# Attention scores of the second half of the queries: one float32 product per head in place of three products on high and low parts

**Profiler page.** How to read it: one execution, slowest core, us unless ns; L and a number is a source line. 1 busy time by engine, 2 the same in 40 slices (tenths; PEclk the granted TensorE clock), 3 DMA queues, 4 the chain that set the end, 5 groups by cost and what they waited for, 6 DMA issues and landing times.

```text
span 1527.7 us, 30089 instructions
## 1 busy us (share of the span) xinstructions
PE 1500.7 (98%) x10112; PEld 1378.8 (90%) x10112; DVE 1316.0 (86%) x2661; ACT 699.8 (46%) x1894; POOL 487.6 (32%) x331
## 2 busy tenths in 40 slices
PE   6998999999999999999999999999999999999998
PEld 5888899999999999999999999999999999998887
DVE  6767999999999999999999999999999988889564
ACT  5664444444444444444444444444444444445441
POOL 0112333333333333333333333333333333332000
PEclk9999999999999999999999999999999999999999
DMA  6111111110011111111001111111110000000011
GB/s 238 52 47 40 35 34 34 35 34 20 32 35 34 34 34 34 34 34 34 29 22 34 34 34 34 34 34 34 34 34 20 32 18 17 17 9 1 14 45 52
DMA packets 25765, 55.81 MB, mean 37 GB/s; under 512 B 2704, under 2 KB 3472, under 8 KB 25744
## 3 DMA queue, kind: packets, MB, share of 16 engines
q1 hardware_dynamic: 25744, 55.53, 11.0%
HBM read 51.33 MB, written 4.19 MB: 36 GB/s over the span
## 4 chain that ended last, share of the span: by engine, by line
PE 96%; DVE 2%; ACT 1%; DMA 0%; issue 0%; POOL 0%; ACTq 0%
PE ps L287 28%; PE ps L288 28%; PE ps L289 28%; PE ps L460 4%; PE ps L389 4%; PE ps L453 2%; PE ps L295 1%; PE ps L446 1%; PE ps L342 0%; DVE pT_lo L730 0%; DVE bn L692 0%; DVE qT_lo L730 0%; DMA x<-x_in 0%; DVE rope_s L889 0%; DVE x L812 0%; DVE scales L737 0%
## 5 line engine op out<-in xcount | busy, mean ns | idle before, releaser
L1019 POOL TENSOR_TENSOR rope_c<-rope_c,rope_s 128x512 f32<-128x512 f32 x128 | 164.5, 1285 | 478.3 <-DVE rope_s L889 478.3
L287 PE MATMUL ps<-xs_hi,w_hi 128*128 128x256 f32 x1024 | 290.3, 284 | 0.0
L288 PE MATMUL ps<-xs_hi,w_lo 128*128 128x256 f32 x1024 | 290.3, 284 | 0.0
L289 PE MATMUL ps<-xs_lo,w_hi 128*128 128x256 f32 x1024 | 290.3, 283 | 0.0
L646 ACT ACTIVATE probs<-ps,nmax 128x128 f32<-128x128 f32 (+1 forms) x512 | 208.5, 424 | 73.4 <-DVE nmax L916 73.2
L287 PE MATMUL ps<-w_hi,oT_hi 128*128 (+2 forms) x576 | 233.8, 406 | 0.9 <-DVE oT_lo L730 0.9
L288 PE MATMUL ps<-w_hi,oT_lo 128*128 (+2 forms) x576 | 226.0, 392 | 0.0
L289 PE MATMUL ps<-w_lo,oT_hi 128*128 (+2 forms) x576 | 225.6, 392 | 0.0
L529 ACT ACTIVATE xs_hi<-xT 128x1024 fp32r (+1 forms) x64 | 68.1, 1064 | 302.1 <-PE ps L289 302.1
L287 PEld LDWEIGHTS ps<-xs_hi,w_hi 128*128 128x128 f32 x1024 | 197.3, 193 | 0.0
L288 PEld LDWEIGHTS ps<-xs_hi,w_lo 128*128 128x128 f32 x1024 | 197.2, 193 | 0.0
(11 more groups left out here) (101 smaller groups left out, 3375.9 us busy)
## 6 DMA issues: line engine op xcount, KB each, us to landing
codes<-w_codes SPq DMA_DIRECT2D x64, 320.0 KB
scales<-w_scales SPq DMA_DIRECT2D x64, 320.0 KB
out<-x SPq DMA_DIRECT2D x8, 512.0 KB, 2.8
x<-x_in SPq DMA_DIRECT2D x1, 2560.0 KB, 13.6
xT<-f_weights SPq DMA_DIRECT2D x7, 320.0 KB, 6.3
codes<-f_weights SPq DMA_DIRECT2D x7, 320.0 KB
x<-x_in SPq DMA_DIRECT2D x3, 512.0 KB, 4.9
cosq<-cos_q SPq DMA_DIRECT2D x1, 128.0 KB, 13.0
```

Of the source, the lines that this page charges most:

```text
L287: pe.matmul(ps, a_hi, b_hi, start=first, stop=False, skip_group_check=True)
L288: pe.matmul(ps, a_lo, b_hi, start=False, stop=False, skip_group_check=True)
L289: return pe.matmul(ps, a_hi, b_lo, start=False, stop=last, skip_group_check=True)
L1019: pool.tensor_tensor(q, q, rope_s[:, 2 * b:2 * b + 2, :], ALU.add).then_inc(rope_done[b], 1)
```

**Old kernel.**

| what | value |
|---|---|
| median of 3 runs | 1529.59 us (1529.53 to 1530.19) |
| span of the profiled execution | 1527.7 us |
| TensorE busy (PE) | 1500.7 us, 98% of the span |
| its weight loads (PEld) | 1378.8 us, 90% |
| VectorE busy (DVE) | 1316.0 us, 86% |
| ScalarE busy (ACT) | 699.8 us, 46% |
| GpSimd busy (POOL) | 487.6 us, 32% |
| share of TensorE in the chain that ended last | 96% |

**Task.**

```python
q = rope(h @ dequant(q_codes, q_scales))     # 32 heads of 128
k = rope(h @ dequant(k_codes, k_scales))     # 8 heads of 128, each used by 4 query heads
v = h @ dequant(v_codes, v_scales)
scores = einsum('bhqd,bhkd->bhqk', q, k) * HD ** -0.5 + causal_mask
attn = softmax(scores, axis=-1)
out = einsum('bhqk,bhkd->bhqd', attn, v)
x = x + out.transpose(0, 2, 1, 3).reshape(b, s, NH * HD) @ dequant(o_codes, o_scales)
```

**Modification.** The scores of the second 128 queries are made by one float32 product per head, on the second half of the rotated q (`rope_c`) and on k as it is copied from its transpose. The copy of k, `kT`, grows from 128 to 256 keys. The high and low parts of q and k are no longer made, and the waits for them are gone; the projection of the next k and v, and the copy of v, wait for the copy and the transpose of k in their place.

```diff
@@ buffers
-        qT1_hi = sb("qT1_hi", [P, 512], F32R)
-        qT1_lo = sb("qT1_lo", [P, 512], F32R)
-        kT = sb("kT", [P, P])
-        kT_hi = sb("kT_hi", [P, S], F32R)
-        kT_lo = sb("kT_lo", [P, S], F32R)
+        kT = sb("kT", [P, S])
@@ TensorE: scores(i, t)
                     for h in range(REP):
-                        mm = pe.matmul(s_ps[:, h * P:(h + 1) * P], rope_c[:, h, 0:P], kT[:, :],
+                        mm = pe.matmul(s_ps[:, h * P:(h + 1) * P], rope_c[:, h, 0:P], kT[:, 0:P],
                                        start=True, stop=True, skip_group_check=True)
                     mm.then_inc(s_done[0], 1)
                     return
-                pe.wait_ge(qtl_done, n)
-                pe.wait_ge(ktl_done, n)
                 need(pe, ptl_done[1], i)
                 need(pe, ptl_done[2], i)
                 for h in range(REP):
                     at = 512 + h * S
-                    mm = split_product(s_ps[:, at:at + S], [q[:, h * P:(h + 1) * P] for q in (qT1_hi, qT1_lo)],
-                                       (kT_hi[:, :], kT_lo[:, :]), True, True)
+                    mm = pe.matmul(s_ps[:, at:at + S], rope_c[:, h, P:S], kT[:, :],
+                                   start=True, stop=True, skip_group_check=True)
                 mm.then_inc(s_done[1], 1)
@@ TensorE: project_kv(j, slot)
-                need(pe, ktl_done, j)
+                need(pe, kt_copied, j)
                 need(pe, vl_done, j)
@@ ScalarE
             def k_copies(n):
                 act.wait_ge(kt_done, n)
-                split_hi(kT[:, :], kv_ps[:, 0:P], kt_copied)
-                split_hi(kT_hi[:, :].rearrange("p (t k) -> p t k", t=HALVES),
-                         kv_ps[:, :].rearrange("p (t k) -> p t k", t=HALVES)[:, :, 0:P], kth_done)
-
-            def q_hi(n):
-                act.wait_ge(rope_done[0], n)
-                act.wait_ge(rope_done[1], n)
-                split_hi(qT1_hi[:, :].rearrange("p (h t) -> p h t", h=REP), rope_c[:, :, P:S], qth_done)
+                split_hi(kT[:, :].rearrange("p (t k) -> p t k", t=HALVES),
+                         kv_ps[:, :].rearrange("p (t k) -> p t k", t=HALVES)[:, :, 0:P], kt_copied)
 
             def item(i, first=False, last=False, stage=True, prep=True):
                 n = value(act, i + 1)
                 need(act, o_done[1], i)
-                act.wait_ge(ktl_done, n)
+                act.wait_ge(kt_done, n)
...
                     k_copies(nj)
-                    q_hi(nj)
@@ VectorE
-            def qk_lo(j):
-                n = value(dve, j + 1)
-                dve.wait_ge(kth_done, n)
-                split_lo(kT_lo[:, :].rearrange("p (t k) -> p t k", t=HALVES),
-                         kv_ps[:, :].rearrange("p (t k) -> p t k", t=HALVES)[:, :, 0:P],
-                         kT_hi[:, :].rearrange("p (t k) -> p t k", t=HALVES), ktl_done)
-                dve.wait_ge(qth_done, n)
-                split_lo(qT1_lo[:, :].rearrange("p (h t) -> p h t", h=REP), rope_c[:, :, P:S],
-                         qT1_hi[:, :].rearrange("p (h t) -> p h t", h=REP), qtl_done)
...
                     accumulate(i - 1, 1)
-                if not last:
-                    qk_lo(i + 1)
                 out_lo(n, 0)
```

More of the change, by code:

```diff
@@ L179, in build @@
         ptl_done = [sem(f"ptl{k}_done") for k in range(3)]
-        qtl_done, ktl_done = sem("qtl_done"), sem("ktl_done")
         ol_done = [sem("ol0_done"), sem("ol1_done")]
@@ L186, in build @@
         pth_done = [sem(f"pth{k}_done") for k in range(3)]
-        qth_done, kt_copied, kth_done = sem("qth_done"), sem("kt_copied"), sem("kth_done")
+        kt_copied = sem("kt_copied")
         oh_done = [sem("oh0_done"), sem("oh1_done")]
@@ L671, in _ @@
             stage_hi(1)
-            q_hi(1)
             group_hi(PIECES)
@@ L980, in _ @@
             rope(0, 1)
-            qk_lo(0)
             item(0, first=True)
```

**Outcome.** New time over old: 1.0094, so slower.

The changed kernel takes 1543.79 us (four runs, 1543.56 to 1544.21) against 1529.56 us before: 14.2 us slower, ratio 1.0094 with a 95% interval of 1.0080 to 1.0107. The forecast was slower, 1552.5 us, with a range from 1546 to 1558; the side was right, the size was not.

The account below looks back on a forecast made before the run. TensorE, busy for all of a 600 us stretch, was taken to bound the kernel. Per item 1.8 - 1.43 = +0.36 us, times 64 items +23 us, gave 1552.5 us, between 1546 and 1558.

Parts of the forecast that it names:

- the float32 products cost TensorE more than the three split passes: Attention scores, per item: four float32 products take 1.8 us where twelve split products took 1.43, +0.36 us.
- the new waits open no gap: TensorE's new waits, on k's copy and q's rotation: first-half products wait for both already, so no new gap should open.
- The forecast's way to the other side: New float32 products: a pass paid mostly per instruction, 0.111 us; item saves 0.54 us, 1495 us; faster by over 0.2%: 0.04.
- the pass of 256 columns: New scores on TensorE: one float32 pass about as long as a 512-column split product, 0.23 us; eight take 1.75 to 1.83.
- 23 us for 64 items: Whole attention: +0.36 us per item on TensorE from the new products, times 64 items.
- what leaves VectorE and ScalarE ends no wait of TensorE, and brings nothing: Attention stage: dropping VectorE's subtractions for q (0.68 us) and k and two ScalarE copies ends no TensorE wait, gains nothing.

**Why the forecast had the side right and the size wrong.**

- **The main cause: the float32 products cost TensorE more than the three split passes, and TensorE has no idle time in an item.** Per item, four float32 products of 256 columns, eight pieces in the chain of waits, take 1.73 us where twelve float32r passes took 1.43. The period of an item went from 20.05 to 20.36 us with TensorE busy for all of a 600 us stretch both times, and 0.307 us times 64 items is 19.6 us. With the new products alone, and the high and low parts still made and waited for, the kernel took 1549.3 us, 19.8 over the 1529.55 before. The forecast had this mechanism, and also that the new waits open no gap. The Trainium skill, in "FP8 and Floating Point Precision" under "TensorE Precision Notes", says that a true float32 product is four passes through the array. The trace agrees roughly: one product of 256 columns takes 0.43 us, 3.6 times the 0.12 us of one float32r product of 256 columns. It leaves two records, and the forecast counted each of them as a pass.
- **That a float32 pass goes by columns, and not by instruction, held.** The forecast's way to the other side was that it goes by instruction, so that the four products take 0.89 us and the kernel 1495. The products' eight pieces took 1.73 us instead, nearly twice the 0.89 of the products with half the columns, and splitting each new product into two of 128 columns cost 0.05 us per item in the chain, not nothing and not double.
- **A term was mis-sized: the pass of 256 columns.** The forecast took 0.22 to 0.23 us for it, from a float32r pass of 512 columns, and 1.8 us for eight; it was 0.216 and 1.73. Its 23 us for 64 items were 19.6, so 3.3 us of the miss are here. The row of 128 columns, 0.111 us, was the nearer one to scale: twice 0.111, less a little fixed part.
- **The step that failed: that what leaves VectorE and ScalarE ends no wait of TensorE, and brings nothing.** It was read from the steady items, where it is right: VectorE lost 30 us of work in 600 and the period went only by the products. It is wrong for the first two items, whose preparation is not hidden behind steady work. Before, TensorE waited there 2.8 us for the low part of q (1.53 and 1.29). From GpSimd's last addition for the first q to the third item's first scores the kernel went from 43.06 to 39.54 us, and as the products of two items in it are dearer by 0.6, 4.1 us came back. Two runs show it. With the new products in place and the parts still made, taking only TensorE's waits for them away made 1549.3 us into 1545.0, 4.3 less. With only the low parts left out of the kernel before, and as many passes, this stretch was 4.2 us shorter; the kernel took 1526.2 us, 3.4 less, which also holds 1.6 us of clock at the end and, against it, 2.3 us more in the steady items that nothing explains.
- **Of these 4.1 us, 2.8 are the waits; most of the rest is the granted clock, and that the wait lowers it is not shown.** Before, the clock fell to 1.2 GHz at about 136.6 us, when the first wait had only just begun (1.00 from 136 to 136.5 us and 0.64 in the half microsecond behind it), and stayed there until about 143.5. In the changed kernel it fell at the second item and not there, from about 151.2 to 154.6 us (0.69 from 150 to 155.5 us, and 1.00 before). The shorter spell costs about 1 us less, an estimate from the products, which take twice as long in it. With the low parts left out the clock fell at the first item all the same (0.57 from 136 to 140 us), with no wait for a low part ahead of it. In all of these kernels TensorE stood idle for 2.64 or 2.65 us just before the first scores; the idle time ahead does not tell here in which kernel the clock falls.
- **The end of the attention gave 1.6 us more, by the clock, and that was luck.** From the last transposes of the probabilities to the feed-forward stage the same work took 7.73 us before, with the granted clock at 0.66 in it, and 6.14 after, with 1.00. The idle times of TensorE ahead of it are alike: 0.69 and 1.37 us before, 0.65 and 1.37 after. With the new products in place and the parts still made and waited for it took 6.14 us as well, and with the parts made but not waited for it took 7.7 again, at 0.67. So neither the parts nor the waits for them decide it. Why the clock falls in some executions, and how often, is open.
- **The whole, in the profiled executions:** +19.6 us by the products, -4.1 at the start, -1.7 at the end (1.6 of them the clock), and +0.6 because the attention began that much later (134.54 against 133.95), in code that was not changed. That is 14.4 us, the difference of the two spans (1542.1 and 1527.7), where the runs' medians give 14.2. Of the forecast's miss of 8.7 us the pass is 3.3, the start 4.1 and the end 1.7, less 0.6 for the later beginning. The pass alone (1549.2), or the start alone (1548.4), would have left the time within its range.

**What to carry to other kernels.**

Count a float32 product in its passes as the chain of waits shows them, and compare pass times at the same number of columns: where TensorE has no gap, two double-cost passes are dearer than three plain ones, 1.73 us against 1.43 here, however much work the split gives the other engines. And when work leaves an engine that is hidden in the steady loop, read the first and last items on their own too: they have less to hide behind. Waits of 2.8 us there were worth 4.1 here. A difference of 1 to 2 us between two kernels can also be a spell of the lower clock that one profiled execution has and the other has not, so compare the granted clock of the same stretch in both before giving it a cause.

**What the runs showed that was not expected.**

- **The subtraction that TensorE waited for took 2.11 us, three times its usual 0.68.** Before, VectorE and GpSimd were as follows between 135 and 139 us (start, length, engine):

```profile
135.98 2.10 DVE L730 TENSOR_TENSOR qT_lo<-rope_c,qT_hi 128x512 fp32r<-128x512 f32 x1 [1.40 <-ACT qT_hi L529]
```

```profile
135.18 2.35 POOL L1013 TENSOR_TENSOR xs_lo<-xT,xs_hi 128x1024 fp32r<-128x1024 f32 x1
137.49 1.99 POOL L1003 TENSOR_TENSOR w_lo<-scales,w_hi 128x640 fp32r<-128x640 f32 x1
```

  VectorE's piece ended at 138.08, 0.55 us after GpSimd's operation ended at 137.53, and 0.6 is about what the piece takes at the second item (0.61). With the new products alone it took 2.17 us in the same place. The Trainium skill, in "SBUF — State Buffer" under "SBUF: two separate sides", says that the two engines share a pair of ports when VectorE reads two inputs from SBUF and GpSimd reads SBUF too, as here, and that the one which starts first holds it for its whole instruction while the other waits. The trace agrees in its times; no run here took the two apart.
- **Without the wait the lower clock at the start came later, and did not go.** With the parts waited for, the first item's four new products took 3.78 us, and with the wait taken away 1.73. But there the lower clock came at the second item, where the products of the first half took 1.63 us in place of 0.89.
